# An attention and feed-forward layer: two weight casts taken from POOL's queue, and loads, stores and LayerNorm tiles of the first stages regrouped

## The chip, the cores and the metric

One Trainium2 chip, all eight NeuronCores, one launch. Each core computes half of the query rows of one of the four batch elements and gets its own inputs, so the cores do not talk to each other. The time is in device microseconds, that of the slowest core. Of before there are three runs, with their median, and one profiled execution.

## The reference

The layer normalises its input and adds attention and a feed-forward part to it:

```python
xn = _layernorm(x, axis=-1)
x = x + _L0_attn_ref(xn, w_qkv, w_out) + _L0_ffn_ref(xn, W1, W2, W3)
```

`x` is (4, 4096, 2048) in float32. The attention has 16 heads of 128, is causal, and ends in `out @ w_out`. The feed-forward part is `fwht(silu(xn @ W1.T) * (xn @ W3.T)) @ W2.T` with 8192 hidden columns; `fwht` is a normalised Hadamard transform of these columns.

## The kernel before, in words

The program is written with a small recorder, `Rec`: the Python code calls `R.op` and `R.dma` in some order, and each engine then runs its own calls in that order. A wait holds back all that stands behind it on its engine. All DMAs are issued at line 71, those of `"scalar"` from ScalarE (ACTq in the trace), those of `"sync"` from SyncE (SPq), those of `"gpsimd"` from POOL.

`build_program` first issues five casting copies on POOL, one behind the other: `wv`, `wk`, `wq`, `wout` and `w2` from float32 to the bf16 DRAM tensors `WVB`, `WKB`, `WQB`, `WOB` and `W2B`. The first four are 8 MB each when written, `W2B` is 32 MB. Then `_phase12` records the projections and the preparation of the weights, `_phase3` the attention, `_phase4` the feed-forward part and the output projection. Only `_phase12` and the casts are touched by the change.

`_phase12` has three stages, one per projection, and the tile `sW` holds the whole weight of the stage in bf16 (16 chunks of 128 rows).

- Start: four LayerNorm tiles (`ln_tile_emit`: the load of `sX`, sums and variance on VectorE, the square and the root on ScalarE, line 147 and line 157, then 16 transposes on TensorE into `sXT`, line 177), each followed by two weight blocks. Then `load_resident` brings `WVB` into `sW`.
- V stage (line 491): eight groups of 512 rows, in each four steps `vc` of 64 matmuls. After a step come one LayerNorm tile of the next group and two weight blocks. The 16 stores of a group's V tile, `VS<-sVst`, stand at the group's end on ScalarE, and the next group's first matmul waits for all of them, since there is one `sVst` with one guard.
- K stage (line 540): eight groups of 16 columns `kc`; each result is evacuated on ScalarE into one of two `sKev` buffers and stored from SyncE; after every second column comes a weight block.
- Q stage (line 576): four groups of 16 columns `qc`; after every fourth column a LayerNorm tile of the next group, then a block of W2 (`w2_unit`).

A weight block (`prep_unit`, 128 of them) loads 1 MB of `w1` or `w3` into one of two `sWld` buffers, casts it on ScalarE (line 368), transposes it on TensorE (line 378), copies it on VectorE (line 385) into `sWst` and stores it from SyncE:

```python
R.dma("scalar", sWld[:, s, :], ..., wldg[s], waits=(sWld_free[s],))
ld = (wldg[s], wldg[s].n)
R.op("scalar", ..., waits=(ld, sWldB_free[s]), inc=aS)
```

A block of W2 (`w2_unit`, 16 of them) loads four tiles of 512 KB from `W2B` into two `sW2ldB` buffers, transposes them into `sStgA` (line 415, line 421), and multiplies 16 slices by a Hadamard matrix (line 433); each result is scaled on ScalarE into one of two `sW2ev` buffers (line 440) and stored by one DMA from ScalarE.

Of the kernel before, what the change touches and what calls it, by code (L numbers as in the profile page):

```python
# [8 lines left out]
BF16 = mybir.dt.bfloat16  # L9
# [180 lines left out]
def build_program(debug=False):  # L190
# [19 lines left out]
    WVB = nc.dram_tensor("WVB", [D, D], BF16, kind="Internal").ap()  # L210
    WOB = nc.dram_tensor("WOB", [D, D], BF16, kind="Internal").ap()
    W2B = nc.dram_tensor("W2B", [D, FH], BF16, kind="Internal").ap()
# [19 lines left out]
    with ExitStack() as es_all:  # L232
# [22 lines left out]
        WVR = R.dma("gpsimd", WVB[:, :], wv[:, :], R.sem("cwv"))  # L255
# [3 lines left out]
        W2R = R.dma("gpsimd", W2B[:, :], w2[:, :], R.sem("cw2"))  # L259

        H = dict(xf=xf, xo=xo, wq=WQB, wk=WKB, wv=WVB, wout=WOB, w1=w1,
# [3 lines left out]
                 w2b=W2B, W2R=W2R,  # L265
                 ONES=ONES, WKR=WKR, WVR=WVR, WQR=WQR, WOR=WOR)
# [20 lines left out]
def _phase12(nc, R, H):  # L287
    with ExitStack() as es:
# [27 lines left out]
        w2ldg = [R.sem("p1_w2ld0"), R.sem("p1_w2ld1")]  # L316
# [7 lines left out]
        kSg = [R.sem("p1_kS0"), R.sem("p1_kS1")]  # L324
        vsS = R.sem("p1_vsS")
        qSg = [R.sem("p1_qS0"), R.sem("p1_qS1")]
        wSg = R.sem("p1_wS")
        w2Sg = [R.sem("p1_w2S0"), R.sem("p1_w2S1")]

        xf, xo, w1, w3 = H["xf"], H["xo"], H["w1"], H["w3"]  # L330
        wq, wk, wv, w2b = H["wq"], H["wk"], H["wv"], H["w2b"]
# [11 lines left out]
        sVst_free = [None]  # L343
        sKev_free = [None, None]
        sWld_free = [None, None]
        sWldB_free = [None, None]
        sWst_free = [None]
        sW2ldB_free = [None, None]
        sW2ev_free = [None, None]
        sStgA_guard = [None]  # L350
        xnt_mark = [None, None]
        state = {"prep": 0, "w2": 0}

        def prep_unit():
# [18 lines left out]
            for k in range(4):  # L373
                pb = (pi * 4 + k) % 2
                for q in range(4):
# [9 lines left out]
                     lambda e, k=k, pb=pb: e.tensor_copy(  # L385
                         out=sWst[:, 0, 512 * k:512 * (k + 1)], in_=pWT[pb][:]),
                     waits=(tdone, sWst_free[0]), inc=vS)
# [3 lines left out]
            R.dma("sync", W13S[u, :, off:off + D], sWst[:, 0, :], wSg,  # L391
                  waits=(evdone,))
            sWst_free[0] = wSg

        def w2_unit():
# [5 lines left out]
            for j in range(4):  # L401
                dc = 4 * dcb + j
                jb = j % 2
                R.dma("scalar", sW2ldB[:, jb, :],
                      w2b[128 * dc:128 * (dc + 1), 2048 * hh:2048 * (hh + 1)],
                      w2ldg[jb], waits=(sW2ldB_free[jb], H["W2R"]))
                ld = (w2ldg[jb], w2ldg[jb].n)
                for k in range(4):
                    pb = (wi * 16 + j * 4 + k) % 2
                    for q in range(4):  # L410
                        a = 4 * k + q
                        w = (ld, CONST, pWT_free[pb], sStgA_guard[0]) \
                            if q == 0 else ()
# [13 lines left out]
                sW2ldB_free[jb] = (tW, tW.n)  # L427
            stg_ready = (vS, vS.n)
            for k in range(16):
# [8 lines left out]
                eb = k % 2  # L438
# [706 lines left out]
```

How the kernel before makes its waits and increments, by code:

```python
            def body(eng, lst=tuple(lst)):  # L94
                for item in lst:
                    if item[0] == "w":
                        eng.wait_ge(item[1].h, item[2])
                    else:
                        _, fn, inc, k = item
                        ins = fn(eng)
                        if inc is not None:
                            ins.then_inc(inc.h, k)
```

## Time and profile before

| what | us |
|---|---|
| median of three runs (11482.9 to 11554.85) | 11508.23 |
| the profiled execution's own time | 11456.75 |
| span of its slowest core, core 2 | 11455.1 |
| spans of the eight cores | 11170.7 to 11455.1 |

Over the span TensorE is busy 60%, VectorE 22% and ScalarE 20%. The spans of the stages on core 2: the start 723.7 us, the V stage 1206, the K stage 1232, the Q stage 1010, attention 3355, and the rest 3825.

To read it: the profile is that of the slowest core of one execution. The number in brackets behind a row of the timeline is the idle time of that engine just before the row and what ended it. Rows of the timeline merge equal instructions that follow each other (x64), and a row of ACTq or SPq is the issue of a DMA, not its transfer. Matmul ends are modelled.

### The profile page before, as it was taken

The page shows a single profiled execution, that of the slowest core. Times are in us where ns is not written, and L with a number is a line of the kernel's source. Part 1 is how long each engine was busy: PE and PEld are TensorE (multiplying, and loading weights), DVE is VectorE, ACT ScalarE, POOL GpSimd, SP SyncE. Part 2 cuts the span into 40 slices and gives each one's busy share as a digit, 9 for nine tenths or more (in the row PEclk, how much of TensorE's full clock was granted, in tenths as well). Part 3 has the DMA queues.
Part 4 walks back from the last instruction along what each step waited for, and adds up shares of the span by engine and source line. Part 5 has one row for each costly group of instructions (what it writes and reads, how often), then busy time and mean ns, then how long its engine had stood idle before and what let it go on. Part 6 is the DMA issues. An engine that isn't in the chain of part 4 may idle for free.

```text
span 11455.1 us, 85270 instructions; the slowest of 8 cores (11170.7 to 11455.1 us)
## 1 busy us (share of the span) xinstructions
PE 6851.4 (60%) x30720; PEld 3136.3 (27%) x30720; DVE 2539.0 (22%) x4098; ACT 2276.2 (20%) x2498; POOL 4.9 (0%) x12
## 2 busy tenths in 40 slices
PE   0035555555545554444444444459979988997997
PEld 0012222222222222222222222224434433433443
DVE  0022232000021115445444444430000000000000
ACT  0011111111112223433434434331001101100100
POOL 0000000000000000000000000000000000000000
PEclk9987667777766666666666666678888897887887
DMA  9963343333232230000000000013343343334333
GB/s 121 124 140 125 132 132 133 111 104 111 101 123 95 95 109 29 31 30 33 29 33 31 25 33 31 30 71 129 128 147 130 128 131 144 124 118 136 125 117 126
DMA packets 340024, 1100.48 MB, mean 96 GB/s; under 512 B 37408, under 2 KB 144032, under 8 KB 271008
## 3 DMA queue, kind: packets, MB, share of 16 engines
q1 hardware_dynamic: 127776, 591.52, 14.7%
q10 hardware_dynamic: 209280, 436.30, 12.1%
q0 software_dynamic: 2560, 67.21, 5.2%
q8 instruction: 258, 4.23, 0.2%
q14 instruction: 150, 1.23, 0.0%
HBM read 969.15 MB, written 260.05 MB: 107 GB/s over the span
## 4 chain that ended last, share of the span: by engine, by line
PE 49%; DMA 17%; DVE 11%; issue 9%; ACT 6%; another core or an unknown queue 5%; ACTq 2%; SPq 0%; DVEq 0%; POOL 0%; POOLq 0%
PE p4pG L1032 9%; PE p4pUp L979 9%; PE p4pLin L987 9%; DMA sWld<-w 7%; PE pMM L540 5%; PE pMM L491 4%; DVE sCM L815 3%; PE p3pTT L676 3%; DMA sQc<-QS 3%; DVE sS L790 2%; PE pMM L576 2%; PE p3pS L774 2%; DMA W2S<-sW2ev 2%; PE p3pO L710 2%
## 5 line engine op out<-in xcount | busy, mean ns | idle before, releaser
L676 PE MATMUL p3pTT<-cIdB,sP 128*128 128x128 bf16 x5120 | 566.5, 278 | 1415.8 <-DVE sPT L692 1166.6
L979 PE MATMUL p4pUp<-sXnTc,sW13t 128*128 128x512 bf16 x4096 | 1079.2, 425 | 79.3 <-DMA sW13t<-W13S 79.3
L987 PE MATMUL p4pLin<-sXnTc,sW13t 128*128 128x512 bf16 x4096 | 1078.6, 424 | 0.0
L1032 PE MATMUL p4pG<-sH,sW2t 128*128 128x512 bf16 x4096 | 1043.0, 426 | 35.0 <-ACT sFM L1061 20.4
L676 PEld LDWEIGHTS p3pTT<-cIdB,sP 128*128 128x128 bf16 x5120 | 453.8, 127 | 1779.5 <-issue 1772.9
L378 PE MATMUL pWT<-cIdB,sWldB 128*128 128x128 bf16 x2048 | 259.1, 307 | 1120.3 <-ACT sWldB L368 1072.4
L815 DVE TENSOR_REDUCE sCM<-sS 128x1 f32<-128x1024 f32 x640 | 774.7, 1217 | 529.0 <-ACT sS L808 496.5
L828 ACT ACTIVATE sP<-sS,sNM 128x1024 bf16<-128x1024 f32 (+3 forms) x256 | 621.5, 2428 | 991.7 <-DVE sNM L822 991.7
L774 PE MATMUL p3pS<-sK,sQc 128*128 128x512 bf16 x1280 | 542.6, 550 | 449.5 <-DMA sQc<-QS 434.4
L1002 DVE TENSOR_TENSOR sHb<-p4pLin,sSil 128x512 bf16<-128x512 f32 x256 | 177.1, 692 | 2021.6 <-ACT sSil L997 1925.5
L979 PEld LDWEIGHTS p4pUp<-sXnTc,sW13t 128*128 128x128 bf16 x4096 | 436.4, 107 | 679.4 <-issue 558.9
L1032 PEld LDWEIGHTS p4pG<-sH,sW2t 128*128 128x128 bf16 x4096 | 437.3, 107 | 640.2 <-issue 520.5
L987 PEld LDWEIGHTS p4pLin<-sXnTc,sW13t 128*128 128x128 bf16 x4096 | 436.0, 106 | 597.4 <-issue 487.7
L385 DVE COPY sWst<-pWT 128x512 bf16<-128x512 bf16 x512 | 208.7, 424 | 1736.3 <-PE pWT L378 1605.0
L491 PE MATMUL pMM<-sW,sXT 128*128 128x512 bf16 x2048 | 491.1, 405 | 169.1 <-DMA VS<-sVst 131.1
L710 PE MATMUL p3pO<-sPT,sV 128*128 128x512 bf16 x1280 | 549.2, 523 | 52.5 <-ACT sPT L698 52.5
L540 PE MATMUL pMM<-sXT,sW 128*128 128x512 bf16 x2048 | 542.6, 432 | 36.8 <-DMA sW<-WKB 36.8
L378 PEld LDWEIGHTS pWT<-cIdB,sWldB 128*128 128x128 bf16 x2048 | 197.1, 136 | 1198.0 <-issue 1196.7
L177 PE MATMUL pT<-cIdB,sXn 128*128 128x128 bf16 x768 | 97.3, 304 | 711.1 <-DVE sXn L163 698.9
L965 ACT ACTIVATE sH<-p4pB 128x512 bf16<-128x512 f32 x256 | 152.8, 597 | 1839.9 <-PE p4pB L958 1839.9
L698 ACT ACTIVATE sPT<-p3pTT 128x1024 bf16<-128x1024 bf16 x320 | 326.5, 1020 | 739.1 <-PE p3pTT L676 733.5
L368 ACT ACTIVATE sWldB<-sWld 128x2048 bf16<-128x2048 f32 x128 | 244.4, 1909 | 964.3 <-DMA sWld<-w 964.3
(61 smaller groups left out, 4619.3 us busy)
## 6 DMA issues: line engine op xcount, KB each, us to landing
sW13t<-W13S SPq DMA_DIRECT2D x256, 1024.0 KB, 5.7
sWld<-w ACTq DMA_DIRECT2D x128, 1024.0 KB, 5.8
sW2t<-W2S ACTq DMA_DIRECT2D x512, 256.0 KB, 2.7
W13S<-sWst SPq DMA_DIRECT2D x128, 512.0 KB, 3.2
W2B<-w POOLq DMA_DIRECT2D x1, 32768.0 KB, 658.0
sX<-xf SPq DMA_DIRECT2D x32, 1024.0 KB, 7.1
sW2ldB<-W2B ACTq DMA_DIRECT2D x64, 512.0 KB, 4.7
W2S<-sW2ev ACTq DMA_DIRECT2D x256, 128.0 KB, 2.1
```

Of the source, the lines that this page charges most:

```text
L378: lambda e, s=s, dc=dc, pb=pb, q=q: e.transpose(pWT[pb][:, 128 * q:128 * (q + 1)], sWldB[:, s, 128 * dc:128 * (dc + 1)], cIdB[:]),
L491: e.matmul(pMM[pb][:], sXT[:, gb, dc, 128 * ts4:128 * (ts4 + 1)], sW[:, dc, 512 * vc:512 * (vc + 1)], start=(dc == 0), stop=(dc == NDC - 1)),
L540: lambda e, b=b, kc=kc, dc=dc, pb=pb: e.matmul(pMM[pb][:], sW[:, dc, 128 * kc:128 * (kc + 1)], sXT[:, b, dc, :], start=(dc == 0), stop=(dc ...
L676: lambda e, jb=jb, i2=i2, sub=sub, par=par: e.transpose(pTT[:, sub, 128 * i2:128 * (i2 + 1)], sP[:, par, i2, 128 * jb:128 * (jb + 1)], H[" ...
L698: lambda e, jp=jp, slot=slot: e.activation(out=sPT[:, slot:slot + 2, :], in_=pTT[:, :, :], func=AF.Identity),
L710: lambda e, par=par, jb=jb, nb=nb: e.matmul(pO[par][:], sV[:, par, jb, :], sPT[:, jb % 4, :], start=(jb == 0), stop=(jb == nb - 1)),
L774: lambda e, par=par, i2=i2, j5=j5, k=k, pp=pp: e.matmul(pS[pp][:, k, :], sQc[:, par, 128 * i2:128 * (i2 + 1)], sK[:, par, 512 * j5:512 * ( ...
L815: lambda e, i2=i2, bi=bi, j0=j0: e.reduce_max(sCM[:, i2, bi:bi + 1], sS[:, i2, 512 * j0:512 * (j0 + 2)], axis=AX.X),
L828: lambda e, i2=i2, kv=kv, par=par: e.activation(out=sP[:, par, i2, 0:kv], in_=sS[:, i2, 0:kv], func=AF.Exp, bias=sNM[:, par, i2:i2 + 1], a ...
L979: lambda e, b=b, b3=b3, dc=dc: e.matmul(pUp[b][:], sW13t[:, b3, 128 * dc:128 * (dc + 1)], sXnTc[:, dc, :], start=(dc == 0), stop=(dc == ND ...
L987: lambda e, b=b, b3=b3, dc=dc: e.matmul(pLin[b][:], sW13t[:, b3, D + 128 * dc:D + 128 * (dc + 1)], sXnTc[:, dc, :], start=(dc == 0), stop= ...
L1032: lambda e, b=b, d8=d8, u=u: e.matmul(pG[:, d8, :], sW2t[:, b, 128 * d8:128 * (d8 + 1)], sH2[:, u, :], start=(u == 0), stop=False),
```

## The change

1. Two of the five casting copies, of `wv` and `w2`, are taken from POOL. `wv` is loaded in float32 in 16 chunks between the first four LayerNorm tiles and cast on ScalarE straight into `sW` (`wv_chunk`). The eight weight blocks that stood there go to the V stage, two at the end of groups 0 to 3.
2. `w2_unit` loads W2 in float32 into `sWld` and casts each tile on ScalarE into one `sW2ldB`.
3. The V stores go out after each step `vc`, four at a time, with a guard for each of the four parts of `sVst`; four copies of 128 columns out of PSUM become one of 512. The first matmuls of a group wait for the transposed tile that they read and not for all four.
4. `sKev` and `sW2ev` get four buffers instead of two, `sWst` two instead of one; the `sX` loads are issued in four parts, the stores of K, Q, W13 and W2 and the float32 W2 loads in two.
5. In the Q stage the blocks of W2 come after columns 0, 5, 9 and 13, and the LayerNorm tiles after columns 1 to 4.

```diff
-        WVR = R.dma("gpsimd", WVB[:, :], wv[:, :], R.sem("cwv"))
         WKR = R.dma("gpsimd", WKB[:, :], wk[:, :], R.sem("cwk"))
         WQR = R.dma("gpsimd", WQB[:, :], wq[:, :], R.sem("cwq"))
         WOR = R.dma("gpsimd", WOB[:, :], wout[:, :], R.sem("cwo"))
-        W2R = R.dma("gpsimd", W2B[:, :], w2[:, :], R.sem("cw2"))
...
+        def wv_chunk(c):
+            s = c % 2
+            wvr = wv.rearrange("(c p) n -> p c n", p=128)
+            for i in range(4):
+                R.dma("scalar", sWld[32 * i:32 * (i + 1), s, :],
+                      wvr[32 * i:32 * (i + 1), c, :],
+                      wldg[s], waits=(sWld_free[s],) if i == 0 else ())
+            ld = (wldg[s], wldg[s].n)
+            R.op("scalar",
+                 lambda e, c=c, s=s: e.activation(out=sW[:, c, :],
+                                                  in_=sWld[:, s, :],
+                                                  func=AF.Identity),
+                 waits=(ld,), inc=aS)
+            sWld_free[s] = (aS, aS.n)
...
         for ts in range(4):
             ln_tile_emit(xf, 0, ts, 0, 0)
-            prep_unit()
-            prep_unit()
-        xnt_mark[0] = (vS, vS.n)
-        wv_rdy = load_resident(wv, H["WVR"], None)
+            tmark[0][ts] = (vS, vS.n)
+            for c in range(4 * ts, 4 * ts + 4):
+                wv_chunk(c)
+        wv_rdy = (aS, aS.n)
...
             for j in range(4):
                 dc = 4 * dcb + j
-                jb = j % 2
-                R.dma("scalar", sW2ldB[:, jb, :],
-                      w2b[128 * dc:128 * (dc + 1), 2048 * hh:2048 * (hh + 1)],
-                      w2ldg[jb], waits=(sW2ldB_free[jb], H["W2R"]))
-                ld = (w2ldg[jb], w2ldg[jb].n)
+                s = j % 2
+                for i in range(2):
+                    R.dma("scalar", sWld[64 * i:64 * (i + 1), s, :],
+                          w2[128 * dc + 64 * i:128 * dc + 64 * (i + 1),
+                             2048 * hh:2048 * (hh + 1)],
+                          wldg[s], waits=(sWld_free[s],) if i == 0 else ())
+                ld = (wldg[s], wldg[s].n)
+                R.op("scalar",
+                     lambda e, s=s: e.activation(out=sW2ldB[:, 0, :],
+                                                 in_=sWld[:, s, :],
+                                                 func=AF.Identity),
+                     waits=(ld, sW2ldB_free[0]), inc=aS)
+                cast_done = (aS, aS.n)
+                sWld_free[s] = cast_done
...
-                R.dma("scalar",
-                      W2S[:, 2 * a:2 * a + 2, 512 * dcb:512 * (dcb + 1)],
-                      sW2ev[:, eb, :], w2Sg[eb], waits=((aS, aS.n),))
+                ev = (aS, aS.n)
+                for i in range(2):
+                    R.dma("scalar",
+                          W2S[32 * i:32 * (i + 1), 2 * a:2 * a + 2,
+                              512 * dcb:512 * (dcb + 1)],
+                          sW2ev[64 * i:64 * (i + 1), eb, :], w2Sg[eb],
+                          waits=(ev,) if i == 0 else ())
...
+                vgrp_done = (vS, vS.n)
+                for hq in range(4):
+                    h = 4 * vc + hq
+                    R.dma("scalar", VS[h, :, 4 * g:4 * (g + 1), :],
+                          sVst[:, h, :, :], vsSg[vc], waits=(vgrp_done,))
                 if g < 7:
                     ln_tile_emit(xf, g + 1, vc, (g + 1) % 2, 0)
...
-            for h in range(NH):
-                R.dma("scalar", VS[h, :, 4 * g:4 * (g + 1), :],
-                      sVst[:, h, :, :], vsS, waits=(vst_done,))
-            sVst_free[0] = vsS
+            if g < 4:
+                prep_unit()
+                prep_unit()
...
-                if qc % 4 == 3:
-                    if g < 3:
-                        ln_tile_emit(xo, g + 1, qc // 4, (g + 1) % 2, 32)
-                        if qc == 15:
-                            xnt_mark[(g + 1) % 2] = (vS, vS.n)
+                if qc in (0, 5, 9, 13):
                     w2_unit()
+                if 1 <= qc <= 4 and g < 3:
+                    ln_tile_emit(xo, g + 1, qc - 1, (g + 1) % 2, 32)
+                    if qc == 4:
+                        xnt_mark[(g + 1) % 2] = (vS, vS.n)
```

How the change moves instructions is shown at three places, with the names that the trace uses too. At the end of the program's start ScalarE's order before is this (`sWld<-w` and L368 are a weight block's load and cast, L147 and L157 belong to a LayerNorm tile):

```order
L368 ACTIVATE sWldB<-sWld 128x2048
L71 DMA sW<-WVB 128x2x2048 x8
L147 ACTIVATE sXn,sStat<-sX 128x2048
L157 ACTIVATE sStat<-sStat,cEps 128x1
L71 DMA sWld<-w 128x1x2048
```

And after, where L487 is the cast of a wv chunk and L362 that of a weight block:

```order
L71 DMA sWld<-wv 32x2048 x4
L487 ACTIVATE sW<-sWld 128x2048
L71 DMA VS<-sVst 128x512 x4
L147 ACTIVATE sXn,sStat<-sX 128x2048
L157 ACTIVATE sStat<-sStat,cEps 128x1
L71 DMA sWld<-w 128x1x2048
```

The load and cast of a wv chunk, which stand here for the last of sixteen times, take the place of the weight blocks and of the loads of `sW`; the first four V stores stand ahead of the next tile's L147, where before they came only at the group's end, sixteen together.

In the Q stage ScalarE's order around the first group's first block of W2 before (L586 evacuates a projection column, L440 a Hadamard product):

```order
L586 ACTIVATE sKev<-pMM 128x512 x4
L147 ACTIVATE sXn,sStat<-sX 128x2048
L157 ACTIVATE sStat<-sStat,cEps 128x1
L71 DMA sW2ldB<-W2B 128x2048 x4
L440 ACTIVATE sW2ev<-pSA 128x512
L71 DMA W2S<-sW2ev 64x2x512
```

And the end of the loads after, where L407 casts a tile and L445 scales a Hadamard product:

```order
L71 DMA sWld<-w 64x2048 x2
L407 ACTIVATE sW2ldB<-sWld 128x2048
L71 DMA sWld<-w 64x2048 x2
L407 ACTIVATE sW2ldB<-sWld 128x2048
L445 ACTIVATE sW2ev<-pSA 128x512
L71 DMA W2S<-sW2ev 32x2x512 x2
```

The four loads that stood together are now each followed by a cast that waits for it, and each scaled product by two stores. On TensorE the 64 projection matmuls that followed this block before are cut up by LayerNorm transposes (L177) after:

```order
L606 MATMUL pMM<-sXT,sW 128x512 x16
L420 MATMUL pWT<-cIdB,sW2ldB 128x128 x64
L438 MATMUL pSA<-sStgA,cH 128x512 x16
L606 MATMUL pMM<-sXT,sW 128x512 x16
L177 MATMUL pT<-cIdB,sXn 128x128 x16
L606 MATMUL pMM<-sXT,sW 128x512 x16
```

A column of 16 matmuls and a tile's 16 transposes take turns there four times, and before the tile stood ahead of the W2 block.

## Rows read from the trace of the kernel before

**Rows 1.** Windows by stage: busy us of PE, PEld, DVE, ACT, POOL; clock, DMA share, GB/s

```profile
0.00:723.70 723.70, 24.30 (x192) 18.18 (x193) 37.06 (x74) 27.74 (x23) 4.90 (x12) 1.00 0.98 132
723.70:1930.00 1206.30, 656.78 (x3392) 337.29 (x3392) 368.37 (x1014) 169.22 (x138) 0.00 (x0) 0.72 0.37 123
...
1966.00:3198.00 1232.00, 659.22 (x3072) 319.88 (x3072) 104.44 (x256) 198.60 (x192) 0.00 (x0) 0.75 0.31 106
...
3265.00:4275.00 1010.00, 556.56 (x2496) 243.15 (x2494) 179.80 (x376) 218.60 (x356) 0.00 (x0) 0.62 0.29 94
```

**Rows 2.** DMA issues: KB each, median us from issue to landing

```profile
W2B<-w POOLq DMA_DIRECT2D x1, 32768.0 KB, 658.0
...
WVB<-wv POOLq DMA_DIRECT2D x1, 8192.0 KB, 85.5
...
WQB<-wq POOLq DMA_DIRECT2D x1, 8192.0 KB, 251.3
```

**Rows 3.** Timeline of the start: start us, us, engine, line, instruction, idle before

```profile
61.94 0.69 ACTq L71 DMA_DIRECT2D sWld<-w  x1
...
109.70 1.91 ACT L368 ACTIVATE sWldB<-sWld 128x2048 bf16<-128x2048 f32 x1 [47.49 <-DMA sWld<-w]
...
164.61 1.91 ACT L368 ACTIVATE sWldB<-sWld 128x2048 bf16<-128x2048 f32 x1 [53.00 <-DMA sWld<-w]
...
723.72 15.35 PE L491 MATMUL pMM<-sW,sXT 128*128 128x512 bf16 x64 [38.03 <-DMA sW<-WVB]
```

**Rows 4.** Timeline of the V stage, end of one group

```profile
845.20 0.88 DVE L503 CAST sVst<-pMM 128x128 bf16<-128x128 f32 x4 [2.57 <-PE pMM L491]
...
849.16 0.29 ACT L157 ACTIVATE sStat<-sStat,cEps 128x1 f32<-128x1 f32 x1 [8.18 <-DVE sStat L153]
...
854.52 1.91 ACT L368 ACTIVATE sWldB<-sWld 128x2048 bf16<-128x2048 f32 x1 [5.06 <-DMA sWld<-w]
...
860.13 1.91 ACT L368 ACTIVATE sWldB<-sWld 128x2048 bf16<-128x2048 f32 x1 [3.71 <-DMA sWld<-w]
...
865.26 14.48 ACTq L71 DMA_DIRECT2D VS<-sVst  x16
```

**Rows 5.** Waits in the V stage: us in total, times, longest

```profile
PE pMM L491 <- DMA VS<-sVst: 131.1, 7, 20.6
```

**Rows 6.** Timeline from the V stage to the K stage

```profile
1930.62 11.10 ACTq L71 DMA_DIRECT2D VS<-sVst  x16
...
1966.31 4.06 PE L540 MATMUL pMM<-sXT,sW 128*128 128x512 bf16 x12 [36.76 <-DMA sW<-WKB]
```

**Rows 7.** Timeline of one W2 block in the Q stage's last group

```profile
4066.93 9.66 ACTq L71 DMA_DIRECT2D sW2ldB<-W2B  x4
...
4084.70 1.01 PE L433 MATMUL pSA<-sStgA,cH 128*128 128x512 bf16 x2 [0.68 <-DVE sStgA L421]
...
4086.12 0.54 ACTq L71 DMA_DIRECT2D W2S<-sW2ev  x1
...
4105.23 7.07 PE L576 MATMUL pMM<-sXT,sW 128*128 128x512 bf16 x23
```

**Rows 8.** Timeline of one LayerNorm tile in the Q stage's first group

```profile
3329.34 16.49 PE L576 MATMUL pMM<-sXT,sW 128*128 128x512 bf16 x64
...
3342.53 0.60 ACT L586 ACTIVATE sKev<-pMM 128x512 bf16<-128x512 f32 x1 [2.86 <-PE pMM L576]
3345.98 0.60 ACT L586 ACTIVATE sKev<-pMM 128x512 bf16<-128x512 f32 x1 [2.86 <-PE pMM L576]
...
3347.02 0.43 SPq L71 DMA_DIRECT2D sX<-xo  x1
...
3352.43 1.91 ACT L147 ACTIVATE sXn<-sX 128x2048 bf16<-128x2048 f32 x1 [5.85 <-DMA sX<-xo]
...
3355.91 10.12 ACTq L71 DMA_DIRECT2D sW2ldB<-W2B  x4
...
3357.99 1.01 PE L177 MATMUL pT<-cIdB,sXn 128*128 128x128 bf16 x8 [12.16 <-DVE sXn L163]
```

More of the change, by code:

```diff
@@ L323, in _phase12 @@
         tA = R.sem("p1_tA")
[L324 to L331, printed above, removed]
+        kSg = [R.sem(f"p1_kS{i}") for i in range(4)]
+        vsSg = [R.sem(f"p1_vs{i}") for i in range(4)]
+        qSg = [R.sem(f"p1_qS{i}") for i in range(4)]
+        wSg = [R.sem("p1_wS0"), R.sem("p1_wS1")]
+        w2Sg = [R.sem(f"p1_w2S{i}") for i in range(4)]
+        xf, xo, w1, w3, w2 = H["xf"], H["xo"], H["w1"], H["w3"], H["w2"]
+        wq, wk, wv = H["wq"], H["wk"], H["wv"]
         KS, VS, QS, XNT, XFT = H["KS"], H["VS"], H["QS"], H["XNT"], H["XFT"]
@@ L384, in prep_unit @@
                 R.op("vector",
-                     lambda e, k=k, pb=pb: e.tensor_copy(
-                         out=sWst[:, 0, 512 * k:512 * (k + 1)], in_=pWT[pb][:]),
-                     waits=(tdone, sWst_free[0]), inc=vS)
+                     lambda e, k=k, s=s, pb=pb: e.tensor_copy(
+                         out=sWst[:, s, 512 * k:512 * (k + 1)], in_=pWT[pb][:]),
+                     waits=(tdone, sWst_free[s]), inc=vS)
                 pWT_free[pb] = (vS, vS.n)
@@ L390, in prep_unit @@
             sWldB_free[s] = (tW, tW.n)
-            R.dma("sync", W13S[u, :, off:off + D], sWst[:, 0, :], wSg,
-                  waits=(evdone,))
-            sWst_free[0] = wSg
+            for i in range(2):
+                R.dma("sync", W13S[u, 64 * i:64 * (i + 1), off:off + D],
+                      sWst[64 * i:64 * (i + 1), s, :], wSg[s],
+                      waits=(evdone,))
+            sWst_free[s] = wSg[s]
         def w2_unit():
@@ L437, in w2_unit @@
                 mmdone = (tA, tA.n)
-                eb = k % 2
+                eb = k % 4
                 R.op("scalar",
@@ L444, in w2_unit @@
                 pSA_free[pb] = (aS, aS.n)
-                R.dma("scalar",
-                      W2S[:, 2 * a:2 * a + 2, 512 * dcb:512 * (dcb + 1)],
-                      sW2ev[:, eb, :], w2Sg[eb], waits=((aS, aS.n),))
+                ev = (aS, aS.n)
+                for i in range(2):
+                    R.dma("scalar",
[3 more added lines that the diff above has]
+                          waits=(ev,) if i == 0 else ())
                 sW2ev_free[eb] = w2Sg[eb]
@@ L465, in ln_tile_emit @@
             sXn_guard[b] = (tT, tT.n)
+        def wv_chunk(c):
+            s = c % 2
+            wvr = wv.rearrange("(c p) n -> p c n", p=128)
+            for i in range(4):
+                R.dma("scalar", sWld[32 * i:32 * (i + 1), s, :],
[8 more added lines that the diff above has]
+            sWld_free[s] = (aS, aS.n)
         def load_resident(mat, ready_sem, pe_done):
@@ L483, in _phase12 @@
             R.dma("sync", XFT[g, :, :, :], sXT[:, gb, :, :], stg[gb],
-                  waits=(xnt_mark[gb],))
+                  waits=(tmark[gb][3],))
             for vc in range(4):
@@ L553, in _phase12 @@
                 pMM_free[pb] = (aS, aS.n)
-                R.dma("sync",
-                      KS[128 * kc:128 * (kc + 1), 512 * g:512 * (g + 1)],
-                      sKev[:, eb, :], kSg[eb], waits=((aS, aS.n),))
+                ev = (aS, aS.n)
+                for i in range(2):
+                    R.dma("sync",
+                          KS[128 * kc + 64 * i:128 * kc + 64 * (i + 1),
+                             512 * g:512 * (g + 1)],
+                          sKev[64 * i:64 * (i + 1), eb, :], kSg[eb],
+                          waits=(ev,) if i == 0 else ())
                 sKev_free[eb] = kSg[eb]
```

78 lines of the change are left out of this document (37 added, 41 removed).

## The prediction

> **What bounds the kernel now.** I read the table by stage first. Until 723.7 us TensorE has 24 us of work while the DMA engines are 98% busy [rows 1]; no other stage is bound by them. Three stages follow that the change also touches: the V projection to 1930, the K projection to 3198 and the Q projection to 4275, each with TensorE 53 to 55% busy and the DMA engines 29 to 37% [rows 1]. Attention and the feed-forward part after 4275 are not touched, so the change can only move those 4275 us of the 11455.
>
> Why the start is full of transfers stands in the DMA list: five casting copies sit one behind the other on the POOL queue. WV has landed after 85.5 us, the third after 251.3, W2, four times the size, after 658.0 [rows 2]. Beside them a load of 1 MB takes about 50 us: the first sWld is issued at 61.94 and cast at 109.70, the next is cast at 164.61 [rows 3]. Later the same load takes 5.6 us (cast at 854.52, the next load issued under it, cast at 860.13 [rows 4]). The first V matmul starts at 723.72 after a wait of 38 us for sW [rows 3].
>
> In the V stage the period of one vc is matmuls, then a LayerNorm tile, then two weight blocks. ScalarE issues a block's load and then waits for it, so two loads stand between the sqrt at 849.16 and the last cast at 860.13 [rows 4]. At seven group ends TensorE waits for the V stores, 131.1 us in all [rows 5]. In the Q stage a block of four W2 tiles costs 17.8 us from its first load to the first Hadamard matmul, and 20.5 us from there to the next projection matmul [rows 7].
>
> **The change part by part.** All terms go against the profiled execution's 11456.75 us.
>
> *Start.* Two of the five casts go, 40 MB of the 64 MB written; three stay, and the third place in the queue has landed by about 251 + 4 = 255 us [rows 2]. ScalarE's order becomes LayerNorm tile, four wv chunks, four times over, and a chunk is again load, wait, cast. While the casts run I take the steps of [rows 3]: issued at 62, chunks cast at 110, 165 and 220; the fourth is under way when the casts end and arrives near 257. Then a LayerNorm tile (6 us, to 263), twelve chunks at 5.6 (67 us), two tiles (10 us) and the last cast: V starts near 345 instead of 723.7. **-379 us.** Ends: -395 (no chunk slowed at the end) and -325 (the casts land 40 to 50 us later, since ScalarE's queue now never pauses). The eight weight blocks that were hidden here come back in V.
>
> At this place a rule bears on the split into four DMAs. The row gives 47.8 us for one DMA of 1 MB beside the casts [rows 3]. The Trainium skill, DMA: Bandwidth & Descriptors, "Queues, rings and completion order", says that an engine takes turns between its queues packet by packet, and each DMA adds a completion packet per engine. By that rule four DMAs would need 12 turns where one needs 9, an estimate of 64 us per chunk and about 10 us on the start; the sum would be -88 instead of the -98 below.
>
> *V stage.* The stores go out after each vc into buffers guarded per vc, so the 131.1 us of [rows 5] go, and what is late next is the weight block that was there anyway: **-131**. Eight more blocks, two at the end of groups 0 to 3, each one load step of 5.6 us: **+45**. On SyncE their four half stores and the XFT store stand ahead of the next group's first sX load, which has a vc's matmuls, 15 us, to land. The four store issues now stand on ScalarE ahead of the LayerNorm square and wait for VectorE's copy. Sixteen took 14.48 us [rows 4], 0.9 each, so 3.6 us; if each cost only what a lone one would, a third of that. The square, which needed only the tile's load before, now comes after the copy too: the copy ends at 846.1, sqrt was at 849.2, and becomes 846.1 + 1.3 to 3.6 + 2.1 + 0.6. That is 1 to 3.2 us later; I take 2, between equal ends, times 28 vc: **+56**. One copy for four and two sWst buffers: nothing, they lie beside load waits. Together **-30**, ends -90 and +15.
>
> *Handover to K.* Before the WK load stood sixteen store issues, 11.1 us from 1930.62, and K's first matmul was at 1966.31 [rows 6]; now four issues stand there, about 2.5 us. **-10**, ends -15 and 0.
>
> *K stage.* Stores in halves, four buffers. TensorE and ScalarE wait there for the weight load and its cast; SyncE's extra issues are beside that. **0**, ends -15 and +15: nothing in the 64 pairs waits for a store, and nothing shortens the load.
>
> *Q stage, loads.* W2 comes in float32, twice the bytes, and is cast on ScalarE. Before, the tiles were prefetched in pairs: 17.8 us for four [rows 7]. Now a load is issued as the cast ahead of it starts, so four casts stand 5.6 us apart: 5.6 x 4, the last cast 1.9, 0.2, then 2.9 for the last tile's transposes and copy, 27.3. **+9.5 x 16 blocks = +152**, ends +100 (4.8 us a load, since two halves are issued) and +250 (7.1). The single sW2ldB costs nothing: its transposes end 4.4 us after the cast began, before the next load lands. What is queued behind the load wait on ScalarE is the cast itself and then all 16 evacuations, and TensorE waits for these.
>
> *Q stage, stores.* Each of 16 evacuations now has two issues behind it on ScalarE. One costs 0.54 us [rows 7]; I take the same for a half. TensorE's last Hadamard matmul waits for 13 of them: 13 x 0.53 = 6.9 a block, less about 1.5 us of waits for the two store buffers that are now four: 5.4 x 16 = **+86**, ends 0 (a half costs half) and +130.
>
> *Q stage, LayerNorm.* Before, a tile put 9.9 us between the evacuation at 3345.98 and the W2 load at 3355.91; its transposes lay under that load [rows 8]. Now it stands alone behind one projection column: 1.3 us to the sX issue on SyncE, which stands behind both halves of that column's QS store, 5.4 to land, 5.6 from the square at 3352.43 to the transposes at 3357.99 [rows 8], 2.5 for these, 15. **+5.4 x 12 = +65**, ends +30 and +90. Moving it also cuts TensorE's bursts. The 64 matmuls from 3329.34 take 16.5 us though the steady step is 3.45 per 16 [rows 8]: 2.7 lost at the start of a burst. Three groups have four such starts more, at 1.5 each, since their pauses are shorter: **+18**, ends 0 and +40. Q together **+321**.
>
> Sum: -379 - 30 - 10 + 321 = **-98 us**. The profiled execution stands 51 us below the median of the runs, 11508; taken from the median this gives **11410 us**, 0.85% faster.
>
> **The rivals.** (1) *Q stays cheap*: a half store costs half an issue and a halved load lands sooner. For it: a half has half the rows to describe; against it: the issue of a 128 KB store already costs 0.54 us [rows 7], so the price need not follow the size. It takes off the 86 and 16 of the loads (0.25 us each): -200, 11308. The Trainium skill, DMA: Bandwidth & Descriptors, "Anatomy of one DMA", gives 2.0 us plus the bytes at 436 GB/s, an estimate of 4.4 us for 1 MB; the trace shows 5.6 [rows 4], and by the page's figure the sum would be -175.
>
> (2) *The three casts that stay hold the chunks longer*: V starts at 400, so the change gets less than it promises at the start: -43, 11465. For it: 50 us per load beside casts [rows 3]; against it: the first cast took 85.5 us and the next two 82.9 each, with loads beside them all [rows 2].
>
> (3) *Slower: the exposed W2 loads decide.* 64 loads now stand in series with ScalarE, so each microsecond on a load is 64 us. At 5.6 the sum is -98; it passes +115 when a load takes 8.9 us. At 9.0 it is +120, 11628. For it: loads were 50 us where casting copies ran beside them [rows 3]; against it: in Q the DMA engines are 29% busy [rows 1] and no cast runs any more.
>
> **How the numbers follow.** My own sum 0.50, rival 1 0.22, rival 2 0.18, rival 3 0.10. About 1%, 115 us, is what a measurement of this kernel tells from no change. My sum lies close inside that line, so I put 0.30 of its 0.50 within 1% and 0.20 beyond. Faster: 0.20 + 0.22 = 0.42; same: 0.30 + 0.18 = 0.48; slower 0.10. For the range the start's and Q's ends are not all reached together: from -255, cheap stores (86 less), loads of 4.8 us (52 less), a start at 330 (15 less) and 4 at the handover, to +65, V from 390 (45 more), loads of 7.1 us (98 more) and 20 more in V. That leaves out most of rival 3 and the far end of rival 1, some 0.15: 11253 to 11573.
>
> **What would show it.** In the profile after: the first V matmul near 345 (above 400: rival 2); no wait of TensorE for VS; K's 1232 us unchanged; in Q 5.6 us between W2 casts and 1.9 us between evacuations, the stage 1330 us long instead of 1010. Evacuations 1.4 apart mean rival 1, casts 9 apart rival 3. A first V matmul later than 450, or a Q stage under 1100 us, would make the prediction wrong in its mechanism.

## The result and the profile after

| | before | after |
|---|---|---|
| executions, us | 11153.44 to 11554.85 (10) | 11076.61 to 11752.35 (10) |
| median, us | 11425.97 | 11434.66 |
| ratio of the compared executions | | 0.971 (0.968 to 0.974) |
| profiled execution, us (span) | 11456.75 (11455.1) | 11090.9 (11089.3) |

Read as it stands this is 2.9% less, where 11410 us and about 1% were predicted. Neither the ratio nor the medians can be read without one fact: the ratio sets executions of after in which all cores kept their granted clock (11076.61 to 11090.9 us) beside ten of before in which some did not, for one of before in which all do takes 10984 to 11054 us (seven of thirty in the first experiment). Like for like the change made the kernel **0.6% slower** (11077.65, the median of the three, over that of the seven, 11008.98), which lies within the 1% that the prediction takes for no change; that it is a small loss all the same shows in the stages below and in runs 1 and 2.

The view of the cores shows it, with each core's span and its mean granted TensorE clock as a share of full speed. First the profile of before that stands ahead of the prediction, then after, then before once more (run 1):

```profile
core 2: 11455.1 us, clock 0.751
...
core 6: 11170.7 us, clock 0.767
```

```profile
core 0: 11089.3 us, clock 0.774
...
core 2: 11032.6 us, clock 0.775
```

```profile
core 3: 10988.6 us, clock 0.787
core 4: 11005.3 us, clock 0.791
```

The windows by stage say where the time went (columns as in [rows 1]; first of the slowest core of after, then of the slowest core of the new profile of before). In order: start, V, K, Q, attention, feed-forward part; each of the first four runs to the start of the next one.

```profile
0.00:374.42 374.42, 8.09 (x64) 6.02 (x66) 23.84 (x42) 40.69 (x29) 3.61 (x10) 1.00 0.87 132
374.42:1541.94 1167.52, 656.13 (x3459) 347.96 (x3520) 357.77 (x664) 186.50 (x148) 0.00 (x0) 0.73 0.51 149
1541.94:2830.67 1288.73, 658.22 (x3077) 324.16 (x3139) 128.00 (x296) 207.79 (x204) 0.00 (x0) 0.75 0.38 113
2830.67:4340.10 1509.43, 560.22 (x2461) 247.83 (x2494) 179.78 (x376) 340.78 (x420) 0.00 (x0) 0.60 0.38 85
4340.10:7700.10 3360.00, 1414.58 (x7535) 721.66 (x7680) 1608.08 (x2016) 1336.22 (x1249) 0.00 (x0) 0.67 0.09 32
7700.10:11089.30 3389.20, 3034.65 (x13552) 1379.69 (x13824) 216.84 (x320) 317.21 (x528) 0.00 (x0) 0.96 0.44 147
```

```profile
0.00:733.20 733.20, 24.27 (x192) 18.14 (x193) 37.06 (x74) 27.75 (x23) 4.91 (x12) 1.00 0.98 130
733.20:1970.40 1237.20, 655.40 (x3392) 337.15 (x3392) 369.32 (x1016) 169.24 (x138) 0.00 (x0) 0.71 0.39 130
1970.40:3266.30 1295.90, 662.29 (x3136) 324.78 (x3136) 128.06 (x296) 207.48 (x204) 0.00 (x0) 0.75 0.33 112
3266.30:4269.20 1002.90, 548.80 (x2496) 239.32 (x2496) 179.35 (x376) 218.66 (x356) 0.00 (x0) 0.64 0.29 95
4269.20:7643.10 3373.90, 1440.53 (x7680) 724.41 (x7680) 1609.08 (x2016) 1336.51 (x1249) 0.00 (x0) 0.67 0.09 32
7643.10:11005.30 3362.20, 3035.08 (x13824) 1375.47 (x13824) 216.96 (x320) 317.24 (x528) 0.00 (x0) 0.96 0.44 148
```

In the profile of before shown first, the slowest core's feed-forward part was this:

```profile
7632.00:11455.10 3823.10, 3504.70 (x13824) 1487.97 (x13824) 216.84 (x320) 317.21 (x528) 0.00 (x0) 0.83 0.38 130
```

It took 3823 us at a clock of 0.83, and no line of the diff reaches it. At 0.96 it takes 3362 to 3389 in both kernels. The touched part is what counts. After less before it is: start -359, V -70, K -7, Q **+507**, together +71. The start gave nearly what was promised; Q took it back, with more than the 321 allowed for.

In the start of after, the first row of the wv chunks, the casts, and the first V matmul (as [rows 3]):

```profile
76.05 1.82 ACTq L71 DMA_DIRECT2D sWld<-wv  x4
...
141.15 1.91 ACT L487 ACTIVATE sW<-sWld 128x2048 bf16<-128x2048 f32 x1 [64.82 <-DMA sWld<-wv]
...
203.49 1.91 ACT L487 ACTIVATE sW<-sWld 128x2048 bf16<-128x2048 f32 x1 [60.44 <-DMA sWld<-wv]
...
289.67 1.91 ACT L487 ACTIVATE sW<-sWld 128x2048 bf16<-128x2048 f32 x1 [5.38 <-DMA sWld<-wv]
...
296.91 1.91 ACT L487 ACTIVATE sW<-sWld 128x2048 bf16<-128x2048 f32 x1 [5.33 <-DMA sWld<-wv]
...
374.42 10.95 PE L517 MATMUL pMM<-sW,sXT 128*128 128x512 bf16 x44 [36.32 <-ACT sW L487]
```

A chunk takes 62 to 65 us beside the casts, where a load of the same size in [rows 3] took 48 and 55, and mostly 7.2 later, where [rows 4] had 5.6. A W2 block in Q shows the same (the first two casts, two of the scaled products with their stores, the next projection; as [rows 7]):

```profile
2836.26 1.17 ACTq L71 DMA_DIRECT2D sWld<-w  x2
...
2844.19 1.91 ACT L407 ACTIVATE sW2ldB<-sWld 128x2048 bf16<-128x2048 f32 x1 [7.42 <-DMA sWld<-w]
...
2852.28 1.91 ACT L407 ACTIVATE sW2ldB<-sWld 128x2048 bf16<-128x2048 f32 x1 [6.18 <-DMA sWld<-w]
...
2881.57 0.60 ACT L445 ACTIVATE sW2ev<-pSA 128x512 bf16<-128x512 f32 x1 [1.40 <-PE pSA L438]
2882.25 1.17 ACTq L71 DMA_DIRECT2D W2S<-sW2ev  x2
...
2883.57 0.60 ACT L445 ACTIVATE sW2ev<-pSA 128x512 bf16<-128x512 f32 x1 [1.40 <-PE pSA L438]
...
2900.92 4.47 PE L606 MATMUL pMM<-sXT,sW 128*128 128x512 bf16 x10
```

These two casts stand 8.1 us apart, the products 2.00. Over the whole Q stage two casts of a block stand 7.3 to 8.1 us apart, 7.5 in the mean (core 0). From the load to the next projection matmul this block takes 64.7 us, where [rows 7] had 38.3.

### The profile page after: what moved, and what is told of

It reads as the page before. It is cut to its first block, busy times and chain, and to the rows that moved or that the text cites. A ratio compares the mean times of both kernels' runs of the same rounds, so it can differ in the third digit from the quotient of the medians.

```text
span 11089.3 us, 85441 instructions; the slowest of 8 cores (11032.6 to 11089.3 us)
## 1 busy us (share of the span) xinstructions
PE 6331.9 (57%) x30146; PEld 3027.3 (27%) x30720; DVE 2514.3 (23%) x3714; ACT 2429.2 (22%) x2578; POOL 3.6 (0%) x10
## 4 chain that ended last, share of the span: by engine, by line
PE 45%; DMA 19%; DVE 11%; issue 10%; ACT 8%; ACTq 4%; another core or an unknown queue 2%; SPq 1%; DVEq 0%; POOL 0%; POOLq 0%
DMA sWld<-w 11%; PE p4pUp L1012 8%; PE p4pG L1065 8%; PE p4pLin L1020 8%; PE pMM L566 5%; PE pMM L517 4%; DVE sCM L848 4%; ACTq L71 3%; PE p3pTT L709 3%; DMA sQc<-QS 3%; DVE sS L823 2%; PE pMM L606 2%; PE p3pS L807 2%; DMA sAt<-AS 2%
## 5 line engine op out<-in xcount | busy, mean ns | idle before, releaser
L1012 PE MATMUL p4pUp<-sXnTc,sW13t 128*128 128x512 bf16 x4013 | 929.0, 382 | 84.9 <-DMA sW13t<-W13S 80.7
L1020 PE MATMUL p4pLin<-sXnTc,sW13t 128*128 128x512 bf16 x4012 | 920.0, 379 | 4.4
L1065 PE MATMUL p4pG<-sH,sW2t 128*128 128x512 bf16 x4015 | 898.5, 384 | 39.4 <-ACT sFM L1094 20.4
L1012 PEld LDWEIGHTS p4pUp<-sXnTc,sW13t 128*128 128x128 bf16 x4096 | 402.6, 98 | 570.6 <-issue 93.8
L1065 PEld LDWEIGHTS p4pG<-sH,sW2t 128*128 128x128 bf16 x4096 | 404.1, 99 | 533.1 <-issue 62.0
L743 PE MATMUL p3pO<-sPT,sV 128*128 128x512 bf16 x1151 | 502.0, 519 | 69.2 <-ACT sPT L731 50.1
L1020 PEld LDWEIGHTS p4pLin<-sXnTc,sW13t 128*128 128x128 bf16 x4096 | 400.6, 98 | 483.4
L177 PE MATMUL pT<-cIdB,sXn 128*128 128x128 bf16 x768 | 97.4, 303 | 761.7 <-DVE sXn L163 749.3
L841 ACT ACTIVATE sS<-p3pS 128x1024 f32<-128x1024 f32 x352 | 350.5, 1014 | 250.7 <-PE p3pS L807 250.7
```

The lines of the kernel that those rows point to most:

```text
L743: lambda e, par=par, jb=jb, nb=nb: e.matmul(pO[par][:], sV[:, par, jb, :], sPT[:, jb % 4, :], start=(jb == 0), stop=(jb == nb - 1)),
L841: lambda e, i2=i2, j0=j0, pp=pp: e.activation(out=sS[:, i2, 512 * j0:512 * (j0 + 2)], in_=pS[pp][:, :, :], func=AF.Identity),
L1012: lambda e, b=b, b3=b3, dc=dc: e.matmul(pUp[b][:], sW13t[:, b3, 128 * dc:128 * (dc + 1)], sXnTc[:, dc, :], start=(dc == 0), stop=(dc == ND ...
L1020: lambda e, b=b, b3=b3, dc=dc: e.matmul(pLin[b][:], sW13t[:, b3, D + 128 * dc:D + 128 * (dc + 1)], sXnTc[:, dc, :], start=(dc == 0), stop= ...
L1065: lambda e, b=b, d8=d8, u=u: e.matmul(pG[:, d8, :], sW2t[:, b, 128 * d8:128 * (d8 + 1)], sH2[:, u, :], start=(u == 0), stop=False),
```

## The experiments

Two questions stood open: whether the 434 us of the feed-forward part belong to the change (1, 2), and what made Q 501 us longer where 321 were forecast: the split loads, the split stores, the order, or the exposed load itself (3 to 7, 13, 14). The others try the terms of the V stage and a better kernel. Each but 1 and 2 is the kernel after with one edit; 6 makes the same edit at two places, 7 has that of 4 with it, 11 and 12 have several. In this section V and K run from their first to their last projection matmul, and Q from its first to the first load of the attention part; times are means over the cores that kept their clock in that stage. The eight cores' means are, before (run 1's profile): V 1196, K 1210, Q 1007, end of the touched part 4269; after: V 1133, K 1204, Q 1508, end 4339.

**1 and 2. Both kernels again on one chip.**

> The kernel before, unchanged. Theory A: what the change does to the part it touches is a small loss (the profile after gives +65 us: start -349, V -77, Q +499), and the 434 us that the feed-forward part lost, which no line of the diff touches, are its granted clock (0.95 after, 0.83 before), which has nothing to do with the change. Then the kernel before has executions, or dies, too in which the granted clock over the span is about 0.77 on all cores, and these cores end at 4255 (touched part) + 3357 (attention) + 3390 (feed-forward at 0.95) = 11000 to 11050 us. Theory B: the change itself keeps the clock up in the feed-forward part; then no core of the kernel before ends under 11150 us in any execution.

> The kernel after, unchanged, beside the one before on the same chip. Both theories expect 11035 to 11090 us on cores with a granted clock of 0.773 to 0.775 over the span. Theory A: cores of before with such a clock end 0 to 80 us earlier. Theory B: before has none such, and the difference stays near 2.9%.

Before: the profiled execution took 11006.97 us with clocks of 0.786 to 0.791. In its thirty executions the 120 cores with a clock of 0.785 or more ended at 10939 to 11069 us, mean 10985. After: the 23 cores with 0.772 or more ended at 11032 to 11086, mean 11062, 0.7% later. Theory A holds. The change does not keep the clock up: cores of after fell to 0.72 too, and ended at up to 11737 us. Why the cores lose clock in some executions and not in others, no run here shows.

**3. One store per scaled product.**

```diff
-                for i in range(2):
-                    R.dma("scalar", W2S[32 * i:32 * (i + 1), ...], sW2ev[64 * i:64 * (i + 1), eb, :], ...)
+                R.dma("scalar", W2S[:, ...], sW2ev[:, eb, :], w2Sg[eb], waits=(ev,))
```

> After, with each W2S store as one DMA instead of two halves. If an issue costs the same whatever its size (0.54 us for a whole one before, 0.58 for a half after), the step between evacuations falls from 2.00 to 1.4 us, the part of a W2 block from the first Hadamard matmul to the next projection matmul from 27.6 to about 20 us, and the Q stage by 16 x 7 = 112, from 1509 to about 1395 us. Rival: the two halves cost what a whole one does and the step is set by the evacuation and TensorE: Q within 20 us of 1509.

```profile
2886.34 0.60 ACT L445 ACTIVATE sW2ev<-pSA 128x512 bf16<-128x512 f32 x1 [0.76 <-PE pSA L438]
2887.01 0.53 ACTq L71 DMA_DIRECT2D W2S<-sW2ev  x1
2887.70 0.60 ACT L445 ACTIVATE sW2ev<-pSA 128x512 bf16<-128x512 f32 x1 [0.76 <-PE pSA L438]
```

The step from one product to the next is 1.36 us, Q 1381: **-127**. To issue a store of 128 KB costs ScalarE 0.53 us, and one of 64 KB 0.58 (two in 1.17 after); the price doesn't follow the size.

**4. One load per W2 tile.**

```diff
-                for i in range(2):
-                    R.dma("scalar", sWld[64 * i:64 * (i + 1), s, :], ...)
+                R.dma("scalar", sWld[:, s, :], w2[128 * dc:128 * (dc + 1), ...], ...)
```

> After, with each W2 tile of 1 MB loaded by one DMA instead of two. Theory: the split makes the load late (7.9 us between casts against 5.6 for the one-DMA load of W1 and W3 in the V stage); then the casts stand 5.6 us apart, the block's first part falls from 37 to 28 us and Q by 16 x 9 = 146, to about 1363 us. Rival: W2's rows are slow to read (2048 columns out of 8192, 128 pieces of 8 KB, where W1 and W3 are contiguous): the casts stay 7.5 to 8.1 apart and Q stays within 30 us of 1509.

The casts of a block stand 5.2 us apart in the mean, for 7.5 after, and Q is 1359: **-149**. The windows between two casts show the rate (DMA share and GB/s at the end), first of after, then of this run:

```profile
2844.30:2852.30 8.00, 2.02 (x16) 1.46 (x16) 1.70 (x4) 1.82 (x2) 0.00 (x0) 0.50 0.58 131
```

```profile
2839.50:2844.60 5.10, 2.02 (x16) 1.47 (x16) 1.70 (x4) 1.89 (x1) 0.00 (x0) 0.50 0.62 206
```

The DMA engines are as busy, but move 131 GB/s in halves and 206 in one piece: in these two windows a packet of 8 KB, one row of the tile, takes 0.58 us in halves and 0.39 in one piece. So W2's rows are not slow; the split is.

**5. The Q stage's order of before.**

```diff
-                if qc in (0, 5, 9, 13):
+                if qc % 4 == 3:
+                    if g < 3:
+                        ln_tile_emit(xo, g + 1, qc // 4, (g + 1) % 2, 32)
...
                     w2_unit()
-                if 1 <= qc <= 4 and g < 3:
-                    ln_tile_emit(xo, g + 1, qc - 1, (g + 1) % 2, 32)
...
```

> After, with the Q stage's order of before (a LayerNorm tile and then a block of W2 after every fourth column). The prediction's step: a tile alone behind one column costs 5.4 us more than one ahead of a W2 block, 12 x 5.4 = 65, and the shorter bursts of TensorE 18; undone, Q falls by some 83, from 1509 to about 1425 us. Rival: the tile's own chain (load, square, root, transposes, about 17 us) is exposed in either place, and what the old order hides is only the 2.5 us of transposes: Q falls by 30 us or less. Other rival: the tile's square and root now delay the W2 loads, which were prefetched before and are not now, and Q does not fall at all.

Q 1442: **-66**, of the 83 forecast.

**6. One DMA per sX tile and per wv chunk.**

```diff
...
-            for i in range(4):
-                R.dma("scalar", sWld[32 * i:32 * (i + 1), s, :], ...)
+            R.dma("scalar", sWld[:, s, :], wvr[:, c, :], ...)
...
```

> After, with each sX tile and each chunk of wv loaded by one DMA instead of four. If the split is what makes the loads late, chunks come 48 to 50 us apart beside the casts (62 to 65 after) and 5.6 us apart once they have ended (7.2 after); the casts still end near 252 us, four or five chunks are cast by then, and the first V matmul comes at 374 - 12 x 1.6 - 7 = about 348 us, or 340 with a fifth chunk. Rival: the chunks are late because ScalarE's queue never pauses beside the casts; then they stay 60 us apart and V starts at 355 or later.

```profile
62.07 0.39 ACTq L71 DMA_DIRECT2D sWld<-wv  x1
...
112.01 1.91 ACT L483 ACTIVATE sW<-sWld 128x2048 bf16<-128x2048 f32 x1 [49.65 <-DMA sWld<-wv]
...
165.44 1.91 ACT L483 ACTIVATE sW<-sWld 128x2048 bf16<-128x2048 f32 x1 [51.52 <-DMA sWld<-wv]
...
278.76 1.91 ACT L483 ACTIVATE sW<-sWld 128x2048 bf16<-128x2048 f32 x1 [2.91 <-DMA sWld<-wv]
...
283.78 1.91 ACT L483 ACTIVATE sW<-sWld 128x2048 bf16<-128x2048 f32 x1 [3.11 <-DMA sWld<-wv]
...
344.28 6.00 PE L513 MATMUL pMM<-sW,sXT 128*128 128x512 bf16 x21 [27.55 <-ACT sW L483]
```

A chunk takes 50 to 53 us beside the casts and 5.0 without, and V starts at 344 to 348: **-27**. Q fell by 13 (1496); the twelve `sX` tiles are all that the edit changes there.

**7. W2 loads issued behind the cast of the tile two ahead.**

```diff
...
                 sWld_free[s] = cast_done
+                w2_load(4 * wi + j + 2)
```

> After, with each W2 tile loaded by one DMA that is issued right behind the cast of the tile two ahead of it (two tiles are there when a block begins). If the exposed load is what made Q 1509 us long, a block's first part falls from 37 us to 15 to 20 (the single sW2ldB then spaces the casts, 4.4 us for the transposes of a tile), 16 x 17 to 22 = 270 to 350, Q to 1160 to 1240 us. Rival: Q is held by the evacuations and the LayerNorm tiles, and no more than the whole load alone gives comes off: Q at about 1360.

Q is 1241, **-118** beyond what the whole load gave. The casts now wait for the one `sW2ldB` and no longer for a load, 4.5 us apart:

```profile
3038.11 1.91 ACT L416 ACTIVATE sW2ldB<-sWld 128x2048 bf16<-128x2048 f32 x1 [2.63 <-PE pWT L430]
...
3042.64 1.91 ACT L416 ACTIVATE sW2ldB<-sWld 128x2048 bf16<-128x2048 f32 x1 [2.62 <-PE pWT L430]
```

**8. V stores behind the first weight block's load.** `vstores` issues a step's four; it is called between load and cast.

```diff
...
-                    prep_unit()
+                    prep_unit(vstores)
```

> After, with the four V stores of a step issued behind the LayerNorm tile and the load of the first weight block, ahead of that block's cast, so that they lie in its wait. The prediction's step: the four issues ahead of the LayerNorm square make it 1.3 to 3.6 us later per step; the trace after shows the root 1.4 us later. Undone, V falls by 28 x 1.4 = 39 (at most 28 x 1.84 = 52), from 1130 to 1080 to 1090 us. Rival: TensorE has other work then and the square is not what the step waits for: V within 10 us of 1130.

V is 1140, 7 us more, where 39 less were expected. A miss, and TensorE's waits in the V stage tell why (us in total, times, longest), first of after, then of this run:

```profile
PE pWT L372 <- ACT sWldB L362: 225.2, 64, 7.3
...
PE pT L177 <- DVE sXn L163: 211.8, 28, 8.7
```

```profile
PE pWT L374 <- ACT sWldB L364: 267.1, 64, 5.6
...
PE pT L177 <- DVE sXn L163: 176.8, 28, 8.6
```

The wait for the LayerNorm tile fell by 35, as reckoned, and the wait for the weight block rose by 42: its load, behind which the stores are now issued, is cast some 6.8 us after its issue, instead of some 5.5 after the change alone.

**9. Weight blocks' loads two ahead, in V and K.**

```diff
...
             sWld_free[s] = cast_done
+            prep_load(pi + 2)
```

> After, with the load of a W1 or W3 weight block issued right behind the cast of the block two ahead of it, in V and K. Theory: the same exposed wait that Q got was there all along in V and K (one load of 5.6 us per block in series on ScalarE); without it a block costs its transposes and copies, some 4.4 us, and K, one block per two columns, falls by up to 64 x 5.5 = 350, to 850 to 900 us, V by 56 blocks of 1.2 to 3.7 us, to 920 to 1065 us. Rival: the loads then run into the stores of W13S and V and into the LayerNorm loads and come later (a V-stage load beside the four V stores took 6.8 us and not 5.5), or the W13S stores hold SyncE: K stays above 1050.

K takes 811 to 815 us, less than the 850 expected at best, and V 938 to 965: the touched part ends at 3750 to 3813, more than 500 earlier. The exposed load that the change brought to Q had been in V and K all along.

**10. Without the eight blocks in V.**

```diff
-            if g < 4:
-                prep_unit()
-                prep_unit()
```

> After, without the two extra weight blocks at the end of the V stage's groups 0 to 3; eight blocks are then left over and run behind the last Q column. The prediction's step: each costs V one load step of 5.6 us, so V falls by 45, from 1131 to 1086 us. Rival: the extra blocks' own transposes and stores hold the next group's LayerNorm load on SyncE as well, about 8 us each: V at 1065 or less. Other rival: they lie under something else and V stays within 15 us of 1131. Behind the last column each of the eight costs a whole load, cast and transposes, 10 to 12 us, so the touched part as a whole is 35 to 70 us longer if the step holds.

V is 1073, **-60**: 7.5 us a block, nearer the rival's 8 than the step's 5.6. Q with the eight blocks behind it is 65 longer, so the touched part as a whole loses 8, and not the 35 to 70 expected.

**11 and 12. The edits of 3, 4, 6, 7 and 9 together, with that of 5 and without it.**

> After, with all that gave something: sX, wv and W2 loads and W2S stores as one DMA each, W2 loads and weight block loads two ahead of their casts, the Q stage in the order of before. If the gains add up: V starts at 346, V and K as in the run with the blocks ahead, Q 1241 - 128 - 68 - 15 = 1030 us, against 1006 before; the cores whose clock is granted throughout then end 390 us (start) + 65 (V) + what V and K gain ahead of before: under 10600 us even if V and K gain nothing more. Rival: with the stages denser the granted clock falls or the DMA queues run into each other, and Q stays above 1100 or K above 1050.

> The same, with the Q stage in the order of after. If a LayerNorm tile alone behind one column still costs 5.7 us more than one ahead of a W2 block, Q is 68 us longer than in the run with the order of before. Rival: with W2 loaded ahead there is no load left for the tile's transposes to lie under, and the two orders are within 20 us.

The first: V starts at 348 to 353, K takes 812 to 832, Q 1033 to 1039, and the touched part ends at 3247 to 3346. The four executions took 10102 to 10279 us, while before took 11029 to 11461 in eight on the same chip: the slowest of the one is 6.8% under the fastest of the other. The second: Q 1090, so the order of after costs 54 us even with the loads ahead.

**13 and 14. Split by columns instead of partitions.**

```diff
-                    R.dma("scalar", sWld[64 * i:64 * (i + 1), s, :], ...)
+                    R.dma("scalar", sWld[:, s, 1024 * i:1024 * (i + 1)], ...)
```

> After, with each W2 tile still loaded by two DMAs, but halved by columns (128 partitions x 1024) and not by partitions (64 x 2048). Theory P: a DMA to half of the partitions moves its bytes at little more than half the rate and the two follow one another; over all 128 partitions the casts come 5.5 to 6.2 us apart (5.3 for one DMA, 0.8 for the second issue) and Q falls to 1360 to 1400 us. Theory N: it is the number of DMAs; the casts stay 7.5 to 8.1 apart and Q within 30 us of 1509.

> After, with the sX tiles and wv chunks in four DMAs by columns (128 partitions x 512) and not by partitions (32 x 2048). Theory P (partitions): beside the casts a chunk takes 50 to 54 us as with one DMA, without them 5.5 to 6.5, and V starts at 345 to 358. Theory N (each DMA and each of its rows takes a turn against the casting queue, the prediction's rule): four times the rows, 36 turns where one DMA needs 9, so a chunk beside the casts takes well over 65 us, three or fewer are cast before 252, and V starts at 375 or later.

Run 14 does the same to the `sX` tiles and the wv chunks, in four parts of 512 columns. For W2 theory P holds: with two DMAs over all partitions the casts stand 5.3 us apart in the mean (core 0), and Q takes 1361 to 1376.

```profile
2837.37 1.91 ACT L407 ACTIVATE sW2ldB<-sWld 128x2048 bf16<-128x2048 f32 x1 [3.16 <-DMA sWld<-w]
...
2842.94 1.91 ACT L407 ACTIVATE sW2ldB<-sWld 128x2048 bf16<-128x2048 f32 x1 [3.66 <-DMA sWld<-w]
```

At the start both theories miss V's start, since each is right for one half. Beside the casts it is N: the first `sX` tile, issued at 5.8, lands at 178.9 (72.3 after, 58.4 in one DMA), and the first chunk is cast at 247.9, when the casts have ended. From there it is P: chunks come 5.8 to 7.0 us apart, with one at 7.8 and one at 13.4, and V starts at 364 to 370 (the times of the tile and the chunks are core 4's).

The DMA packets in the traces show the turns. While that first tile is under way, the casting copy moves 160 packets beside the tile's 144 with one DMA, 208 beside 192 with four parts by partitions, and 565 beside some 580 with four by columns: about one for one, over 16 engines. A packet of the copy is 32 KB and takes 4.6 to 4.7 us, so the number of the tile's packets, and not its bytes, sets the time.

```profile
178.91 2.29 DVE L142 TENSOR_REDUCE sStat<-sX 128x1 f32<-128x2048 f32 x1 [177.58 <-DMA sX<-xf]
...
247.87 1.91 ACT L487 ACTIVATE sW<-sWld 128x2048 bf16<-128x2048 f32 x1 [64.96 <-DMA sWld<-wv]
...
253.82 1.91 ACT L487 ACTIVATE sW<-sWld 128x2048 bf16<-128x2048 f32 x1 [4.05 <-DMA sWld<-wv]
```

## Why the prediction was wrong, point by point

*The base.* The absolute time failed with "taken from the median this gives 11410". All terms went against a profiled execution whose feed-forward part stood at a clock of 0.83, and the median's executions are longer still. The profile of before showed it: in that part cores 0 to 5 had 0.83 to 0.88, while cores 6 and 7 had 0.96 and ended 98 to 284 us earlier. The prediction rested on one core's windows up to 4275. That the median of after, 11434.66, lies near 11410 is luck: it too comes from executions in which not all cores kept their clock.

*The sum.* Forecast -98 for the touched part, measured +70 (means). By its steps:

| step | forecast | measured |
|---|---|---|
| start | -379 | -359 |
| V | -30 | -62 |
| handover, K | -10 | -10 |
| Q loads | +152 | +267 |
| Q stores | +86 | +127 |
| Q LayerNorm, bursts | +83 | +66 |
| Q, `sX` in four parts | | +13 |
| Q, the rest | | +28 |

The Q rows are what undoing each gave back: 149 + 118 for the loads, 127, 66, 13. Of the 168 us between forecast and measurement 115 are the Q loads, 41 the Q stores and 20 the start; the other rows together take 8 off. The last 28 stay with all of it undone (Q 1035 in run 11 against 1007); the casts of the float32 tiles remain there, but no run shows that they are the cause.

*Start.* Right in its steps: with whole loads the first four chunks are cast at 112, 165, 218 and 256 for the 110, 165, 220 and 257 forecast, and V starts at 344 to 348 for 345. Some of that is luck, for later a whole chunk takes 5.0 for 5.6, and the one that runs beside the store of `XFT` 11.8. What failed is "twelve chunks at 5.6": in four parts by partitions a chunk took 7.2, the one beside that store 16.9, and beside the casts it was 62 to 65 for 50 to 53. The Trainium skill, DMA: Bandwidth & Descriptors, "Queues, rings and completion order", was weighed there, with 64 us for such a chunk. The trace agrees (65.1 and 62.3 for the first two), and run 14 does too, where 36 turns for 9 made the first tile take 173 us for 53. That is not four times as long because some 6 to 8 us do not grow with the turns (53 less 10 packets of 4.6 leaves 7, 173 less 35 of 4.7 leaves 8).

*V.* The stores' wait went (131 in [rows 5], 146.6 in the new profile of before), and the eight blocks cost 60, not 45. What is left for the stores ahead of the square is 147 - 60 - 62 = 25, not 56; that is a remainder and was not measured by itself. The one other place tried, in run 8, is no cheaper.

*Q loads.* The step that sank the sum: "four casts stand 5.6 us apart", with 7.1 as the far end and halves that, if anything, land sooner (4.8). In halves a load took 7.5, in one piece 5.2. So the exposed load by itself cost 118 where 152 was forecast, and the split, to which the sum gave nothing, cost 149 more. Rival 3 had the right mechanism, exposed loads with 64 us for each microsecond (64 x 2.3 is 147), and named 8.9 as its point; it wanted contention for a cause, and the cause was the split by partitions. The Trainium skill, SBUF — State Buffer, "Can I just issue two DMAs to hit both halves?", says that two transfers to the two halves of the partitions run one behind the other and that only one over all 128 gets the full rate. The trace agrees (131 against 206 GB/s; 7.5 us by partitions, 5.3 by columns), and this is the rule against the change that I should have weighed.

*Q stores.* Right in mechanism, 2.00 us a step for the 1.9 forecast. Mis-sized was the second issue: 0.64 us a step (2.00 less 1.36) instead of 0.53, and 127 / 16 = 7.9 a block instead of 6.9; the 1.5 taken off for four buffers was not undone by a run. Rival 1 fell: to issue a half store costs what a whole one does. Nor did a load come in the 4.4 us weighed with it: in one piece it took 5.2. Rival 2 fell: the casts ended near 250 as forecast.

*LayerNorm.* Right in mechanism, 66 us for 83. Its own steps give 14.8 less 9.9, or 4.9 us a tile, not 5.4, and the four steps of the Q loads add up to 27.4, not 27.3; neither changes the account. The 13 us for the `sX` tiles in four parts were not in the sum.

## What to carry to other kernels

Cutting a load over 128 partitions into parts by partitions made it later in each of the three places tried. By columns it cost little in two parts (5.3 us for 5.2), about 1 us of 5.0 in four, and most beside a copy that keeps the DMA engines full (173 us for 53). Where an engine issues a load and then waits for it, issue the load two uses ahead: here that was worth some 690 us (118 in Q, 390 in K, 178 in V), seven times the gain forecast for the change. And before a time is called a base, look at every core's clock, in the untouched stages too.

## What was not expected of the hardware

A load in halves by partitions moved 131 GB/s with the DMA engines 58% busy, one in a piece 206 at 62%: busy share says little of rate, since each packet of 8 KB took 0.58 us instead of 0.39. Beside a casting copy a load took turns with it packet for packet, 4.6 to 4.7 us a turn. With the loads issued ahead K's period of two columns fell from 18.8 (1204 / 64) to 12.7 us (813 / 64). And the V stores cost as much behind a load's issue as ahead of the square, since the load then lands later (6.8 us for 5.5).
